# Three small transfers of the transposed score maxima, issued from SyncE or from ScalarE

## The edit

The wait for `nmT` and the three `dma_start` that place it in `qx` leave SyncE's program. They stand in ScalarE's program instead, directly behind the copy that writes `nmT` and ahead of G. Bytes, sources, targets and the semaphore that counts their landing are the same.

```diff
@@ -460,10 +460,6 @@
                     sp.wait_ge(s["k32_ready"], NB * HALF)
                     for n in range(NBUF):
                         load_context(1, n)
-                sp.wait_ge(s["nmT_ready"], turn + 1)
-                for part in range(3):
-                    sp.dma_start(qx[turn % NBUF][ROWS_S + part:ROWS_S + part + 1],
-                                 nmT[part * H:(part + 1) * H, :]).then_inc(s["nmx_loaded"], 16)
 
             def bulk_load(name):
 
@@ -809,6 +805,10 @@
                             if n:
                                 act.wait_ge(s["nmx_loaded"], n * 48)
                             act.activation(nmT, pv_bank[0:3 * H, :].bitcast(BF16)[:, 0:SQ], ACT.Copy).then_inc(s["nmT_ready"], 1)
+                            act.wait_ge(s["nmT_ready"], n + 1)
+                            for part in range(3):
+                                act.dma_start(qx[n % NBUF][ROWS_S + part:ROWS_S + part + 1],
+                                              nmT[part * H:(part + 1) * H, :]).then_inc(s["nmx_loaded"], 16)
                         elif kind == "G":
                             act.wait_ge(s["oT_mm"], l * NB + n + 1)
                             act.activation(oT, t_bank[1][:, 0:HALF * SQ].rearrange("p (f n) -> p f n", f=HALF), ACT.Copy
```

## The computation

```python
def reference(x, ctx_1024, ...):
    x = x + tanh(g_xattn[0]) * _L0_xattn_ref(_layernorm(x), ctx_1024, mask_BxS2_ik0, ...)
    x = x + tanh(g_ffn[0]) * _L0_ffn_ref(_layernorm(x), ...)
    x = x + tanh(g_xattn[1]) * _L1_xattn_ref(_layernorm(x), ctx_1024, mask_BxS2_bk0, mask_SxS2_bk1, ...)
    x = x + tanh(g_ffn[1]) * _L1_ffn_ref(_layernorm(x), ...)
    return x

def _L0_xattn_ref(x, kv, padding_mask, w_q, w_kv, w_proj, b_proj, ...):
    ...
    attn = jnp.einsum('bhqd,bhkd->bhqk', q, k) * SCALE
    attn = jnp.where(mask == 0, MASK_FILL, attn)
    attn = jax.nn.softmax(attn, axis=-1)
    out = jnp.einsum('bhqk,bhkd->bhqd', attn, v)
    out = out.transpose(0, 2, 1, 3).reshape(B, N1, C)
    return out @ w_proj + b_proj
```

## Where the time went without the edit

| | |
|---|---|
| time, median of 3 runs | 568.44 us (567.86 to 569.26) |
| profiled execution, its own time | 563.61 us |
| its span in the profile | 561.8 us |
| mean granted TensorE clock | 0.926 of full speed |
| TensorE busy | 479.9 us (85%) |
| VectorE busy | 390.1 us (69%) |
| ScalarE busy | 257.9 us (46%) |
| GpSimd busy | 137.5 us (24%) |
| DMA queue of SyncE, share of 16 engines' span | 39.6% |
| DMA queue of ScalarE, share of 16 engines' span | 1.0% |

### One profiled run, no edit

The page is one execution under the profiler, slowest core; times in us unless marked ns, Lnnn a source line. Parts: engine busy times, 40 slices in busy tenths (PEclk is TensorE's granted clock), DMA queues, the critical chain, the costliest instruction groups (busy, mean ns, idle before and its releaser), DMA issues.

```text
span 561.8 us, 10800 instructions
## 1 busy us (share of the span) xinstructions
PE 479.9 (85%) x4005; PEld 326.4 (58%) x4005; DVE 390.1 (69%) x1211; ACT 257.9 (46%) x570; POOL 137.5 (24%) x153
## 2 busy tenths in 40 slices
PE   6675799989999988767667999999999998898985
PEld 3353476666666655643563667666676566465664
DVE  4514678977878776969857448677685784588882
ACT  3612365764854633526531446355364355351320
POOL 2202122465375345202031302213122000011110
PEclk9867599999999979979876999999999999998998
DMA  6386566767738650231025364573552500000000
GB/s 187 74 169 153 102 165 169 155 212 179 158 114 183 145 126 9 59 67 41 1 61 112 107 140 126 115 135 104 107 123 56 135 3 2 1 1 17 9 16 26
DMA packets 42470, 54.27 MB, mean 97 GB/s; under 512 B 19068, under 2 KB 35644, under 8 KB 40846
## 3 DMA queue, kind: packets, MB, share of 16 engines
q1 hardware_dynamic: 41186, 51.83, 39.6%
q10 hardware_dynamic: 1232, 1.74, 1.0%
HBM read 40.44 MB, written 12.95 MB: 95 GB/s over the span
## 4 chain that ended last, share of the span: by engine, by line
DVE 29%; PE 27%; issue 14%; ACT 4%; POOL 1%; DMA 0%; SPq 0%; DVEq 0%; ACTq 0%
PE psum L1511 4%; PE psum L1597 3%; PE psum L1610 3%; PE psum L1579 3%; PE psum L1643 2%; DVE arena L1128 2%; PE psum L1489 2%; PE psum L1435 2%; DVE arena L1124 1%; PE psum L1802 1%; DVE x_stat L910 1%; DVE arena L1387 1%; DVE arena L1384 1%; DVE arena L1380 1%; DVE arena L1375 1%
## 5 line engine op out<-in xcount | busy, mean ns | idle before, releaser
L803 ACT ACTIVATE arena<-psum 125x448 f32<-125x448 f32 x192 | 94.3, 543 | 47.3 <-PE psum L1597 45.5
L1579 PE MATMUL psum<-arena 99*112 99x375 bf16 (+1 forms) x256 | 87.0, 358 | 16.7 <-DVE arena L1124 5.5
L1124 DVE TENSOR_REDUCE arena<-psum 112x1 f32<-112x375 f32 x128 | 66.0, 543 | 31.1 <-PE psum L1579 28.6
L1128 DVE CUSTOM_DVE_ANT_0 arena<-psum,maskqk 112x375 bf16<-112x375 f32 x128 | 68.3, 545 | 19.4 <-issue 17.9
L554 POOL TENSOR_TENSOR arena<-arena 128x750 f32<-128x750 f32 (+1 forms) x32 | 33.9, 1060 | 191.5 <-ACT arena L763 191.5
L1597 PEld LDWEIGHTS psum<-arena 102*125 102x125 bf16 x768 | 67.6, 141 | 14.9 <-ACT arena L803 4.7
L1597 PE MATMUL psum<-arena 102*125 102x112 bf16 x768 | 71.7, 225 | 2.7 <-ACT arena L803 2.7
L1579 PEld LDWEIGHTS psum<-arena 99*112 99x112 bf16 (+1 forms) x256 | 34.0, 135 | 44.4 <-issue 23.1
L1610 PE MATMUL psum<-arena 125*32 125x112 f32 x1536 | 58.2, 270 | 0.0
L1530 PE MATMUL psum<-w_v,arena 128*125 128x256 f32 x180 | 50.1, 402 | 4.6 <-ACT arena L754 4.5
L1511 PE MATMUL psum<-arena,w_k 128*128 128x375 f32 x120 | 45.4, 503 | 4.0 <-DVE arena L1055 4.0
(11 more groups left out here) (211 smaller groups left out, 775.8 us busy)
## 6 DMA issues: line engine op xcount, KB each, us to landing
k_scr<-arena SPq DMA_DIRECT2D x48, 187.5 KB, 2.7
arena<-k_scr SPq DMA_DIRECT2D x16, 562.5 KB, 6.2
arena<-k_scr SPq DMA_DIRECT2D x16, 375.0 KB, 7.4
arena<-in_ctx_n SPq DMA_DIRECT2D x8, 375.0 KB
arena<-k_scr SPq DMA_DIRECT2D x16, 187.5 KB, 8.3
arena<-in_ctx_T SPq DMA_DIRECT2D x8, 375.0 KB, 3.7
q_scr<-arena SPq DMA_DIRECT2D x48, 56.0 KB, 2.6
arena<-q_scr SPq DMA_DIRECT2D x16, 168.0 KB, 3.2
```

What stands on the lines that cost most here:

```text
L803: act.activation(pr[k % NP], t_bank[k % 2][0:KP, 0:GROUP * SQ], ACT.Exp).then_inc(s["p_ready"], 1)
L1124: dve.tensor_reduce(nmax[:, k:k + 1], s_bank[at_bank][0:SQ, 0:SK], AX.X, ALU.max, negate=True).then_inc(s["nmax_ready"], 1)
L1128: dve.tensor_tensor_reduce(masked[at_bank], s_bank[at_bank][0:SQ, 0:SK], maskqk[:, :], 1.0, -2 * INF, ALU.add, ALU.max, accum_out=nmax[:, ...
L1579: pe.matmul(s_bank[at % NS][0:SQ, 0:SK], qx[i][0:rows, k, :], kx[i][0:rows, k, :], start=True, stop=True).then_inc(s["s_mm"], 1)
```

## Timing with the edit

The kernel now needs 1.5% more time.

The change makes the kernel slower: 576.68 us (574.40 to 577.74, 4 runs) beside 568.15 us (566.69 to 569.26, 4 runs) for the kernel before, a ratio of 1.0146 with a 95% interval of 1.0107 to 1.0186, so about 8.3 us of 568. The forecast was 571.9 us, and the median lies 0.2 us above the upper end of its range (576.5 us).

What follows compares the result with a forecast made beforehand. TensorE was taken as nearly always at work, its projection waiting for ScalarE's oT and q32 copies. Losses of 4.1 us less a 0.6 us credit gave 568.4 + 3.5 = 571.9 us, range 568.4 to 576.5 us.

Steps and rivals of the forecast that it cites:

- Nothing is saved in front of the transfers: Ahead of the three nmT transfers: they already follow the copy at once, so the saving is next to nothing.
- The three issues take 1.78 us on ScalarE too: Moved ahead of G, the three issues hold ScalarE for the 1.78 us they take of an engine's sequence.
- Layer 0's middle turns lose 0.2 us each, 1.0 us together: Layer 0's middle turns: q32 copies end about 0.2 us late for the projection in five turns, 1.0 us.
- Layer 1's middle turns lose nothing: Layer 1's middle turns: the slack ahead of the projection just holds, 0.
- The last turn of layer 0 starts its projection 1.2 us late: Layer 0's last turn: the later oT copy moves the projection from 218.57 to 219.8, costing 1.2 us.
- The turn before it loses the same into an idle stretch, 0: Layer 0's turn before the last: the same delay vanishes into an idle stretch waiting for keys, 0.
- SyncE, freed of its wait, starts loads earlier, a credit of 0.6 us: SyncE's queue: context and weight loads start some us earlier, credited with 0.6 us.
- Layer 1's turn 6 costs 1.2 us and turn 7 costs 0.7 us: Layer 1's last two turns: 1.2 us for turn 6, 0.7 us for turn 7, whose drain already awaited these transfers.
- Longer idle stretches can add a fall of the clock, some 4 us each: TensorE's granted clock: longer idle stretches can add a fall like that to 0.50 at about 204 us, some 4 us each.
- The strongest way to the other side: Later projection breaks the idle stretch before the 204 us clock fall; some 5 us return, about 567 us; faster: chance 0.12.

Runs made afterwards that it cites:

- all four variants: The change with issues behind both copies (1.0082), SyncE keeping its wait (1.0155), six more unused matmuls (1.0126), or layer 1's last two turns issuing behind oT (1.0106).

## Afterwards

### Why the prediction had the way right and the size less than half

The kernel became 8.3 us slower (ratio 1.0146, 1.0107 to 1.0186). The main cause, and the only one that the times of whole kernels show, is that three DMA issues occupy ScalarE for 1.8 to 3.1 us directly ahead of a copy (oT) that TensorE's next projection waits for. In the last two turns of each layer nothing stands between the two, so the projection starts up to 2.2 us later. With ScalarE held there by a copy without purpose, and the transfers left on SyncE, the kernel was 3.6 us slower (ratio 1.0064, 1.0039 to 1.0090), although the projection then waited only 1.02 us in each of these turns, where the change made it wait 1.4 to 2.35 us. With the issues moved behind the copies, these waits were gone, and nearly half of the loss with them.

The kernel was then still 4.6 us slower (1.0082, 1.0050 to 1.0114). For a part of this the traces show a second cause: in one turn of layer 0 the small transfers now run beside three large context loads and not ahead of them. They landed 6.2 us after issue instead of 3.4 us, the transposed scores waited 1.01 us for them, and TensorE's clock stayed low for some 20 us instead of 10. With the context loads held back until the transfers had landed, that turn lost 0.72 us instead of 5.03, and the kernel measured 1.0045 (1.0003 to 1.0086). Since this interval overlaps the other, the size of the second cause is not shown, and the 2.5 us that were left (0.2 to 4.9 us) have no cause yet. Both causes are made larger by the clock, which fell from 1.00 to 0.50 behind some of the waits, or came back later.

Point by point:

- *Nothing is saved in front of the transfers.* Right. From the end of the `nmT` copy to the first issue it was, in a middle turn of layer 0, 0.02 us on SyncE (152.92 to 152.94 us) and 0.03 us on ScalarE (154.42 to 154.45 us). The one exception is layer 1's turn 0, where SyncE was busy with other issues and came 2.46 us after the copy (309.13 to 311.59 us); no matmul waited for them there.
- *The three issues take 1.78 us on ScalarE too.* Right in most turns (1.79 to 1.81 us, 1.90 us in the first), wrong in layer 1's turns 4 to 6, where they took 2.75, 3.07 and 2.72 us.
- *Layer 0's middle turns lose 0.2 us each, 1.0 us together.* Too much. From turn 0's copy to turn 6's the kernel lost nothing (-0.06 us). Where the projection waited at all, it was 0.30 us in one turn, and the next turn took it up. A delay of a few tenths in a stretch with other waits behind it does not add up.
- *Layer 1's middle turns lose nothing.* Right for turns 1 to 3 (0.02 us in three turns). Wrong for turns 4 and 5, which cost 0.70 and 1.02 us: after the longer issues the projection waited 0.65 and 0.97 us for the copies of q32.
- *The last turn of layer 0 starts its projection 1.2 us late.* Right in size: the projection stood 1.31 us behind the start of the `nmT` copy before (217.26 to 218.57 us) and 2.64 us after (219.56 to 222.20 us), so 1.33 us.
- *The turn before it loses the same into an idle stretch, 0.* Wrong. From this turn's copy to the next the change added 0.84 us in its profile. TensorE had been idle for 1.32 us ahead of the next scores, and the projection came 1.32 us later, which just fits. But the clock fell behind the projection's wait, so the projection's four matmuls of 128x256 took 1.77 us instead of 1.12 and the fillers 1.06 instead of 0.59 us, and the scores began 0.86 us later, counted from the copy. The sum had also left out that the transposed scores wait for the small transfers. These took 6.0 to 7.3 us to land in the change and in all four variants that issue them from ScalarE beside or behind the context loads. Three of the variants added 4.6 to 5.7 us in this stretch, one only 0.39 us and the change 0.84 us. So the late landing alone does not set the price: up to the next copy the clock was low for some 20 us in the three, for some 9 us with the change and 7 us in the last, and for some 10 us in the kernel before.
- *SyncE, freed of its wait, starts loads earlier, a credit of 0.6 us.* Wrong in sign, and the largest error of the sum: with the issues out of the way of the copies, a kernel that should have gained 0.6 us was 4.6 us slower. SyncE had kept an order as well as a wait. Its three issues stood ahead of the three context loads on one queue. With the issues behind the copies and the loads held until the transfers had landed, landing took 3.6 us again and the kernel measured 1.0045. How much of the 4.6 us this order is worth is open, as said above. SyncE's earlier start as such is not what costs: with SyncE still waiting for the `nmT` copy in every turn, but not issuing, the kernel was as slow as with the change (1.0155, 1.0119 to 1.0190). The Trainium skill, "DMA: Bandwidth & Descriptors", section "Issuing engines are not separate DMA queues", says that transfers started by ScalarE and SyncE run on the same 16 DMA engines and interleave, and that a second issuing engine saves only the issue time. The longer landing agrees with that. It also calls the issue time usually small beside the transfer; here it is 1.78 us beside 2.6 us.
- *Layer 1's turn 6 costs 1.2 us and turn 7 costs 0.7 us.* The mechanism was right and both terms were too small, the first by far. From turn 6's copy to turn 7's it measured 5.61 us, and the stretch from turn 7's copy to the end 1.4 us. In turn 6 the projection moved by 2.24 us (from 1.32 to 3.56 us behind the `nmT` copy), because the issues took 2.72 us. The rest is the clock, 0.57 on average from 452 to 464 us. With six more unused matmuls in that wait the clock held 1.00 and the same stretch added 2.07 us, and with the issues behind the oT copy in these two turns alone 0.46 us.
- *Longer idle stretches can add a fall of the clock, some 4 us each.* Right for layer 1's turn 6, where the fall cost about 3.4 us, and it was left to the range where it belonged in the sum. The change put a wait of 1.42 to 2.35 us ahead of the projection in four turns. The strongest way to the other side, that the fall at about 204 us goes away, did not carry. In the kernel before this fall lies at 202 to 204 us already (0.62 there). In the profile of the change it came at about 201 us and was shorter, but another followed at 214 us.

Left open: why three issues took up to 3.07 us in some turns of layer 1. It is not peculiar to ScalarE, as the same three issues took 2.59 us on SyncE in turn 5 of the kernel before. Nor does it follow the load of the DMA engines, which were 23% to 31% busy while the long ones ran, and 97% or more while others took 1.79 us. Open is also how the 8.3 us divide between the two causes, and whether ScalarE's DMA queue costs something of its own. That 1.0064 and 1.0082 add up to the change's 1.0146 is not proof of a clean split, since the hold was the weaker of the two and each interval is about 0.3% wide to either side.

### What to carry to other kernels

Ask what stands directly behind a DMA issue on an engine that also computes: the issue takes that engine's time (0.5 to 0.6 us each in most turns here, up to 1.56 us), and where the next instruction releases TensorE, that is a delay of the critical path although the engine is only 46% busy. Moving a small transfer to another queue also takes away its place ahead of the large ones, so look for the loads that the old queue issued just behind it. When a delay opens an idle stretch of TensorE, price it with the clock: in one turn here 2.2 us of delay became 5.6 us.

### What the runs showed of the hardware that was not expected

- The length of TensorE's wait alone does not decide whether its clock falls. In layer 1's turn 6, waits of 2.35 and 2.10 us came with some 10 us at 0.50, waits of 1.02 us and (with fillers ahead of it) 0.88 us with none. But in turn 7 a wait of 1.02 us came with a fall too, of some 3 us, and in layer 0's turn 7 a wait of 1.44 us came with none (1.00 from 222 us on, with the change).
- The clock was low for different lengths in the same work: ahead of layer 0's turn 7 the two stretches from 200 to 212 and 212 to 224 us had 0.60 and 0.97 before, 0.86 and 0.72 with the change, 0.61 and 0.54 with the issues behind the copies. The Trainium skill, "TensorE: Matmul & The Clock Gate", section "What's actually happening", says that the same kernel can show different numbers of matmuls at the low clock from run to run, and that there are only two levels, 1.2 and 2.4 GHz. The stretches of two microseconds agree: nearly all are 0.50 or 1.00, the others hold a change of level. The three stretches are of three kernels, but single runs of one kernel differ too: the kernel before had mean granted clocks of 0.908 to 0.930 and times of 562.6 to 571.0 us in one session. The clock explains only a part of that spread, as one run at 0.930 took 565.95 us and the one at 0.908 took 566.56 us.
